# Key and query projection of the looped groups as three float32r passes, and a reordered VectorE prologue

### What does this kernel compute?

```python
h = tok_w[x]                                   # (16, 128, 128)
z = layernorm(h)
Q, K, V = z @ Wq.T, z @ Wk.T, z @ Wv.T         # widths 64, 64, 128
logits = -max(|q|^2 + |k|^2 - 2 Q K^T, 0) / (2 lam^2)
h = h + softmax(logits) @ V
z = layernorm(h)
p = soft decision tree of depth 3 over z       # 8 leaf probabilities per token
h = h + sum_e p[e] * (gelu(z @ w1[e] + b1[e]) @ w2[e] + b2[e])   # 8 experts, hidden 512
```

### Which lines change?

Three things change. In groups 1 to 3, keys and queries come from three float32r passes in place of one float32 product; ScalarE writes the high part of the transposed norm and VectorE subtracts it from the PSUM bank for the low part, once ScalarE's full copy of that bank is through. The high and low parts of the key and query weights are made once. In the prologue VectorE does the first half's moments in one go and its norm ahead of the second half's attention. The high part of weight tile 12 moves from step 2 to step 6.

```diff
@@ -119,6 +119,8 @@
         w2_lo = sb("w2_lo", [P, E, KT, D], f32r)
         x_hi = sb("x_hi", [P, N], f32r)
         x_lo = sb("x_lo", [P, N], f32r)
+        xn_hi = sb("xn_hi", [P, N], f32r)
+        xn_lo = sb("xn_lo", [P, N], f32r)
         g_full = sb("g_full", [P, 2, UT * N])
         g_hi = sb("g_hi", [P, HS, UT * N], f32r)
         g_lo = sb("g_lo", [P, HS, UT * N], f32r)
@@ -126,6 +128,8 @@
         acc = sb("acc", [P, N])
         part = sb("part", [P, 2, N])
         leaf_bc = sb("leaf_bc", [P, E, N])
+        wkqv_hi = sb("wkqv_hi", [P, 2 * HD], f32r)
+        wkqv_lo = sb("wkqv_lo", [P, 2 * HD], f32r)
 
         hid = [ctx.enter_context(nc.psum_tensor(f"hid{i}", [P, UT * N], f32)) for i in range(2)]
         y = [ctx.enter_context(nc.psum_tensor(f"y{i}", [P, N], f32)) for i in range(2)]
@@ -164,6 +168,10 @@
 
         xn_turned = sem("xn_turned")
         xn_t_ready = sem("xn_t_ready")
+        wkqv_hi_done = sem("wkqv_hi_done")
+        wkqv_lo_done = sem("wkqv_lo_done")
+        xn_hi_ready = sem("xn_hi_ready")
+        xn_lo_ready = sem("xn_lo_ready")
         kq_done = sem("kq_done")
         vq_done = sem("vq_done")
         q_ready = sem("q_ready")
@@ -465,6 +473,10 @@
             def turned(c):
                 act.wait_ge(xn_turned, c.turn)
                 nc.scalar.activation(xn_t[:, tokens(c)], c.xn_bank[:, 0:c.nb * S], ACT.Copy).then_inc(xn_t_ready, 1)
+
+            def turned_high(c):
+                act.wait_ge(xn_turned, c.turn)
+                nc.scalar.activation(xn_hi[:, :], c.xn_bank[:, :], ACT.Copy).then_inc(xn_hi_ready, 1)
 
             def keys(c):
                 act.wait_ge(kq_done, c.turn)
@@ -556,6 +568,7 @@
             expert_input(second)
             gelu(0, 0)
             high(0, 0)
+            nc.scalar.activation(wkqv_hi[:, :], wkqv_t[:, 0:2 * HD], ACT.Copy).then_inc(wkqv_hi_done, 1)
             router_tanh(0)
             gelu(0, 1)
             high(0, 1)
@@ -574,6 +587,7 @@
                     if s == 1 and g > 0:
                         leaves_turned(g)
                     if c and s == 2:
+                        turned_high(c)
                         turned(c)
                     if ahead[0] < G:
                         high(*ahead)
@@ -637,6 +651,15 @@
                                              ALU.subtract, ALU.mult)
                 last.then_inc(ln_done[k], 1)
 
+            def projections_low():
+                dve.wait_ge(wkqv_hi_done, 1)
+                dve.tensor_tensor(wkqv_lo[:, :], wkqv_t[:, 0:2 * HD], wkqv_hi[:, :].bitcast(f32),
+                                  ALU.subtract).then_inc(wkqv_lo_done, 1)
+
+            def turned_low(c):
+                dve.wait_ge(xn_t_ready, c.turn)
+                dve.tensor_tensor(xn_lo[:, :], c.xn_bank[:, :], xn_hi[:, :].bitcast(f32), ALU.subtract).then_inc(xn_lo_ready, 1)
+
             def queries(c):
                 dve.wait_ge(kq_done, c.turn)
                 dve.tensor_copy(q_side[HD:P, tokens(c)], c.kq_bank[HD:P, 0:c.nb * S]).then_inc(q_ready, 1)
@@ -793,11 +816,10 @@
             query_norms(second)
             shifts(second)
             attend(first)
-            statistics(1, first)
+            moments(1, first)
             probs_turned(second)
-            mean_and_variance(1, first)
+            normalize(1, first)
             attend(second)
-            normalize(1, first)
             moments(1, second)
             input_low(first)
             normalize(1, second)
@@ -812,8 +834,9 @@
             first_leaves_turned()
             low(0, 1)
             normalize(0, whole(1))
-
-            tiles_high = {2: (12,), 6: (13,), 9: (14, 15)}
+            projections_low()
+
+            tiles_high = {6: (12, 13), 9: (14, 15)}
 
             for g in range(G):
                 n = g + 1
@@ -828,6 +851,8 @@
                     if g == 0 and s in tiles_high:
 
                         weights_high(tiles_high[s])
+                    if c and s == 2:
+                        turned_low(c)
                     if s == 3:
                         mix(g, 0)
                     if s % 2 == 0 and s > 2 and s != 10:
@@ -903,14 +928,25 @@
                 last.then_inc(done, 1)
 
             def keys_queries(c):
-                pe.wait_ge(xn_t_ready, c.turn)
+                if c.group == 0:
+                    pe.wait_ge(xn_t_ready, c.turn)
                 if c.group > 1:
                     pe.wait_ge(out_ready, c.group - 1)
-                mm(c.kq_bank[:, 0:c.nb * S], wkqv_t[:, 0:2 * HD], xn_t[:, tokens(c)], start=True,
-                   stop=True).then_inc(kq_done, 1)
+                if c.group == 0:
+                    mm(c.kq_bank[:, 0:c.nb * S], wkqv_t[:, 0:2 * HD], xn_t[:, tokens(c)], start=True,
+                       stop=True).then_inc(kq_done, 1)
+                else:
+
+                    pe.wait_ge(xn_hi_ready, c.group)
+                    pe.wait_ge(wkqv_lo_done, 1)
+                    mm(c.kq_bank[:, :], wkqv_hi[:, 0:2 * HD], xn_hi[:, :], start=True, stop=False)
+                    mm(c.kq_bank[:, :], wkqv_lo[:, 0:2 * HD], xn_hi[:, :], start=False, stop=False)
+                    pe.wait_ge(xn_lo_ready, c.group)
+                    mm(c.kq_bank[:, :], wkqv_hi[:, 0:2 * HD], xn_lo[:, :], start=False, stop=True).then_inc(kq_done, 1)
 
             def values_queries(pair, b, bank):
 
+                pe.wait_ge(xn_t_ready, pair + 1 if pair < 2 else pair // 2 + len(HALVES))
                 if pair >= 2 and pair % 2:
                     pe.wait_ge(v_ready, pair)
                     pe.wait_ge(q_squared, pair)
```

### What did one profiled run look like?

The page is one execution under the profiler, slowest core; times in us unless marked ns, Lnnn a source line. Parts: engine busy times, 40 slices in busy tenths (PEclk is TensorE's granted clock), DMA queues, the critical chain, the costliest instruction groups (busy, mean ns, idle before and its releaser), DMA issues.

```text
span 224.8 us, 3134 instructions
## 1 busy us (share of the span) xinstructions
PE 217.6 (97%) x1072; PEld 179.8 (80%) x1072; DVE 176.2 (78%) x327; ACT 166.2 (74%) x253; POOL 91.7 (41%) x71
## 2 busy tenths in 40 slices
PE   7996899999999999999999999999999999999995
PEld 7775787888678887888888887888888888888885
DVE  3568699998896798766997798766997775998644
ACT  2077899989587787779687787779687787756840
POOL 4756719959798220213078420213073200222220
PEclk9999999999999999999999999999999999999999
DMA  2299319000001007500001007600000005700001
GB/s 34 51 315 366 121 44 334 3 0 0 0 4 34 12 2 227 197 1 1 0 1 38 12 1 225 200 0 0 0 1 3 0 0 179 245 3 0 0 0 47
DMA packets 11965, 15.18 MB, mean 68 GB/s; under 512 B 1887, under 2 KB 8622, under 8 KB 11950
## 3 DMA queue, kind: packets, MB, share of 16 engines
q1 hardware_dynamic: 10942, 13.80, 19.1%
q0 software_dynamic: 512, 1.05, 1.7%
q10 hardware_dynamic: 496, 0.15, 0.3%
HBM read 13.87 MB, written 1.11 MB: 67 GB/s over the span
## 4 chain that ended last, share of the span: by engine, by line
PE 90%; DVE 3%; DMA 2%; ACT 2%; POOL 1%; issue 1%; ACTq 0%
PE hid L969 13%; PE hid L974 13%; PE hid L970 13%; PE y L1009 12%; PE y L1010 12%; PE y L1014 12%; PE pa L918 2%; PE hid L1020 2%; PE y L1004 2%; PE pa L927 1%; PE pa L909 1%; PE pa L948 1%; PE pa L902 1%; PE pa L942 1%; DMA h<-in_L_tok_w_dram,ids_first 1%; DMA ids_first<-in_x_dram 1%
## 5 line engine op out<-in xcount | busy, mean ns | idle before, releaser
L521 ACT ACTIVATE g_full<-hid,small_t 128x512 f32<-128x512 f32 x120 | 80.3, 688 | 30.2 <-PE hid L974 27.3
L719 DVE TENSOR_TENSOR g_lo<-g_full,g_hi 128x1024 fp32r<-128x1024 f32 x60 | 81.7, 1362 | 15.7 <-ACT g_hi L531 15.0
L406 POOL TENSOR_TENSOR acc<-acc,part 128x512 f32<-128x512 f32 x23 | 34.2, 1485 | 87.3 <-DVE part L733 87.2
L969 PE MATMUL hid<-x_hi,w_hi 128*128 128x512 f32 (+1 forms) x132 | 52.9, 402 | 0.8 <-ACT x_hi L501 0.8
L970 PE MATMUL hid<-x_hi,w_lo 128*128 128x512 f32 (+1 forms) x132 | 50.5, 384 | 0.0
L974 PE MATMUL hid<-x_lo,w_hi 128*128 128x512 f32 (+1 forms) x132 | 50.4, 386 | 0.0
L1009 PE MATMUL y<-g_hi,w_hi 128*128 128x512 f32 x120 | 48.5, 404 | 0.0
L1010 PE MATMUL y<-g_hi,w_lo 128*128 128x512 f32 x120 | 46.9, 391 | 0.0
L531 ACT ACTIVATE g_hi<-g_full 128x1024 fp32r<-128x1024 f32 x39 | 41.3, 1060 | 1.1
L1014 PE MATMUL y<-g_lo,w_hi 128*128 128x512 f32 x120 | 37.1, 390 | 0.0
L969 PEld LDWEIGHTS hid<-x_hi,w_hi 128*128 128x128 f32 x132 | 24.8, 188 | 6.3 <-issue 1.0
(11 more groups left out here) (121 smaller groups left out, 213.9 us busy)
## 6 DMA issues: line engine op xcount, KB each, us to landing
leaf_bc<-leaf_scratch SPq DMA_DIRECT2D x16, 512.0 KB, 5.3
w_raw<-in_L_ffn_w_dram SPq DMA_DIRECT2D x16, 256.0 KB, 6.0
out_dram<-h SPq DMA_DIRECT2D x3, 256.0 KB, 7.1
h<-in_L_tok_w_dram,ids_cols POOLq DMA_INDIRECT x12, 3.4
out_dram<-h SPq DMA_DIRECT2D x2, 64.0 KB, 1.6
out_dram<-h ACTq DMA_DIRECT2D x2, 64.0 KB, 1.6
wv_rows<-in_L_attn_Wv_dram SPq DMA_DIRECT2D x1, 64.0 KB
h<-in_L_tok_w_dram,ids_first POOLq DMA_INDIRECT x4, 2.5
```

Of the source, the lines that this page charges most:

```text
L406: nc.gpsimd.tensor_tensor(acc[:, :], acc[:, :], part[:, e % 2, :], ALU.add).then_inc(added, 1)
L521: last = nc.scalar.activation(to[:, t * N:(t + 1) * N], hid[u % 2][:, t * N:(t + 1) * N], ACT.Gelu, bias=b1_t(e, kp * UT + t))
L719: dve.tensor_tensor(g_lo[:, u % HS, :], g_full[:, u % 2, :], g_hi[:, u % HS, :].bitcast(f32), ALU.subtract).then_inc(g_lo_done, 1)
L969: mm(dst, w_hi, x_hi[:, toks], start=True, stop=False)
```

### What were the times without the change?

| | before |
|---|---|
| median of 3 runs | 226.36 us (226.31 to 226.62) |
| profiled execution, its own time | 226.61 us |
| its span in the trace | 224.8 us |
| TensorE busy | 217.6 us, 97% of the span |
| TensorE weight loads busy | 179.8 us, 80% |
| VectorE busy | 176.2 us, 78% |
| ScalarE busy | 166.2 us, 74% |
| GpSimd busy | 91.7 us, 41% |
| chain that ended last | TensorE 90%, VectorE 3%, DMA 2%, ScalarE 2%, GpSimd 1% |

### What happened to the run time?

The kernel needs nearly the same time, 0.45% less.

The changed kernel took 225.42 us (median of 9 runs, 225.37 to 225.68) against 226.36 us before (9 runs as well): 0.94 us less. The ratio is 0.9955, with a 95% interval of 0.9947 to 0.9963, which is 0.84 to 1.20 us.

What follows compares the result with a forecast made beforehand. The prediction took TensorE as the bound from about 25 us (97% busy, 90% of the chain of waits). Its terms, -0.5 - 0.4 + 0.3 = -0.6 us, gave 225.75 us, range 225.2 to 226.5.

Steps and rivals of the forecast that it cites:

- Three passes save 0.17 us in each of three groups, 0.5 us: Keys and queries on TensorE: three float32r passes take 0.69 us against 0.86 us for the float32 product, saving 0.5 us.
- The prologue brings the dense stretch 0.4 us forward: Prologue: first half's norm 0.8 us earlier, GpSimd's split ending near 21.4 us, TensorE's dense stretch about 0.4 us earlier.
- A stall of 0.3 us in group 0: Group 0, keys and queries: low part ends near 37.7 us, TensorE wants it near 37.45 us, giving back 0.3 us.

### Why was the prediction right in direction and 0.3 us short?

The main cause: the 0.94 us are two savings that add. Keys and queries as three float32r passes (with the cast of weight tile 12 moved out of their way) gave 0.53 us alone, the reordered VectorE prologue gave 0.39 us alone, by the medians. The forecast was 225.75 us, 0.6 us off; 225.42 us was measured.

- *Three passes save 0.17 us in each of three groups, 0.5 us.* Right. The float32 product held TensorE for 0.86 us on the chain of waits, three passes hold it for 3 x 0.23 = 0.69 us, and the changed kernel needs 0.54 us less from the second half's first expert product to the end. The profile shows no wait of TensorE in that stretch, before or after, so what it saves reaches the end whole.
- *The prologue brings the dense stretch 0.4 us forward, because GpSimd's weight split starts and ends earlier.* Right in size, 0.39 us, and in its main mechanism. The points on the way came out too: counted from VectorE's softmax shift of the second half, an event common to both traces, the first half's norm came 0.77 us earlier (0.8 us forecast), and on the clock of the trace before (0.27 us later) the split ended at 21.39 us and the variance step at 21.77 us (21.4 and 21.75 us forecast). Before, the split ran from 20.88 to 22.15 us and the second half's variance step, 0.17 us elsewhere, took 0.66 us beside it and ended at 22.17 us; only then came the inverse deviation, which stands behind the split in GpSimd's queue as well. With the split moved behind the second norm, and nothing else, the variance step took 0.17 us, the deviation came 0.48 us earlier and the kernel took 226.04 us, 0.29 us less by the medians, though the interval of its ratio still includes 1. By the traces the rest of the 0.39 us needs the first half's norm early too: without that, TensorE was still busy with the first half when the second norm was ready. The Trainium skill, on the page "SBUF — State Buffer", section "SBUF: two separate sides", says that VectorE and GpSimd share one pair of ports, and that of a GpSimd instruction and a VectorE one that needs the pair (one in a two-port mode, say) the first to start holds it for its whole length while the other is blocked. This trace agrees for the variance step, which ended 0.02 us after the split; VectorE's statistics and moments beside the same split took 0.48 and 0.25 us, no longer than elsewhere.
- *A stall of 0.3 us in group 0 gives part of it back.* This step failed: TensorE did not wait. The low part was forecast to end near 37.7 us and TensorE to want it near 37.45 us; on that clock (that of the trace before) it ended at 37.26 us and TensorE took it at 37.43 us. The forecast moved TensorE 0.4 us forward but kept ScalarE at its old time, as if it were packed by its own work. ScalarE was not: its gelus wait for TensorE's products. The page before has their 120 in one line, with 30.2 us of idle time in front of them, most of it ended by such a product:

```profile
L521 ACT ACTIVATE g_full<-hid,small_t 128x512 f32<-128x512 f32 x120 | 80.3, 688 | 30.2 <-PE hid L974 27.3
```

  So the first of the copies came forward by the same 0.66 us (from 35.84 to 35.18 us) as the second half's first product did between the two traces (0.39 us of the prologue and 0.27 us of that execution's start). The new 0.29 us copy of the key weights disappeared in the wait that ScalarE had there. Four gelus of group 0, before:

```profile
27.82 2.60 ACT L521 ACTIVATE g_full<-hid,small_t 128x512 f32<-128x512 f32 x4
```

  The same four in the changed kernel, behind the new copy:

```profile
27.04 0.29 ACT L571 ACTIVATE wkqv_hi<-wkqv_t 128x128 fp32r<-128x128 f32 x1
...
27.35 2.40 ACT L533 ACTIVATE g_full<-hid,small_t 128x512 f32<-128x512 f32 x4
```

  These four gelus ran from 27.82 to 30.42 us before and run from 27.35 to 29.75 us after: they end 0.67 us earlier, although they start only 0.47 us earlier. A further 0.1 us comes from the two copies: the second starts 0.48 us after the first, where the forecast added the 0.59 us of a whole record. The low part's room is the same with or without the new prologue: 0.17 us in the changed kernel (it ends at 36.99 us, TensorE takes it at 37.16 us) and 0.20 us with the passes alone (37.39 and 37.59 us).
- *What the forecast left out:* it did not price the move of the weight cast; it let the low part start as soon as ScalarE's copy was through, which holds only with the cast out of the way. With that cast put back ahead of the low part the kernel took 226.06 us, 0.64 us more, and TensorE waited for the low part. Set against the prologue alone (225.94 us), the passes without the moved cast would have cost 0.12 us instead of saving any. The move of the cast without the passes was not run; the profile of before shows no wait of TensorE in the dense stretch that it could have ended.

Without the stall the forecast's own terms give -0.5 - 0.4 = -0.9 us, against -0.94 us measured.

### What carries over to other kernels?

When an engine that sets the pace comes forward, move every engine that waits for it forward too before you look for a new stall; an engine with hardly a gap in its timeline may still be paced by the other one. A product split into passes needs its low part in time, so look at what stands ahead of that part in its engine's queue: here one cast in the wrong place cost more (0.64 us) than the passes saved (0.53 us). And look at what a slow engine is doing just ahead of a short step on the chain: a GpSimd split that nobody was waiting for yet held the second half's norm back, in its own queue or through VectorE's step beside it.

### What did the runs show of the hardware?

VectorE's cast of a 128x512 weight tile took 1.51 us beside GpSimd's splits (tile 12, where it was put back ahead of the low part), and 0.42 us where GpSimd stood still (the shortest of the four casts of the changed kernel). VectorE's subtraction from PSUM, 128x512 as well, took 0.69 us in all three groups of the changed kernel, in the first beside those splits and in the other two with GpSimd idle. And two ScalarE copies of 0.59 and 0.60 us, back to back, start 0.48 us apart: the first holds the queue for less time than its record lasts.
